# Placing of split queries and keys by quad of heads, and half of their projections moved into the row schedule

## What was changed

- The units of the first pair are placed by quad: 64 KB transfers (4 heads) instead of 128 KB (8 heads), all of quad 0 before quad 1, on the queues of SyncE and GpSimd. The weights' columns are ordered so that a quad lies in one half of the partitions.
- The four units of the second pair leave `INTRO` and become items of the row schedule, in `ps_m`. ScalarE makes their first part and a copy, GpSimd the rest of the split (a subtraction, a copy and a subtraction); all are placed by SyncE's queue.
- The projections of the values stand among the first rows instead of ahead of them; the first score follows row unit 12, as before.
- The input `x_t` comes in four loads with a semaphore each, `wqk` in three; the zeros of `causal` are set by GpSimd instead of loaded (512 KB become 64 KB). The loads of `wout`, `x_rows` and `ffn` are issued behind placements.
- The first maxima are sent by ScalarE's queue instead of GpSimd's.

```diff
-PROJ = [("qk", g) for g in range(4)] + [("v", r) for r in range(VUNITS)] + [("qk", g) for g in range(4, 8)]
+EARLY = 4
+PROJ = [("qk", g) for g in range(EARLY)] + [("v", r) for r in range(VUNITS)]
...
+LATE_PROJECTIONS = [(0, 1, 8), (0, 1, 13), (1, 0, 2), (1, 1, 1)]
...
                 if i == TURN_LAG and (j or c):
                     items.append(("turn", j if c else j - 1, 1 - c))
+                if (j, c, i) in LATE_PROJECTIONS:
+                    items.append(("qk", EARLY + LATE_PROJECTIONS.index((j, c, i))))
                 items.append(("unit", j, heads, qt))
...
-INTRO = [("qk", 0), ("qk", 1), ("qk", 2), ("qk", 3), ("v", 0), ("v", 1), ("row", 0), ("v", 2), ("row", 1), ("row", 2),
-         ("v", 3), ("row", 3), ("row", 4), ("qk", 4), ("row", 5), ("row", 6), ("qk", 5), ("row", 7), ("row", 8),
-         ("qk", 6), ("row", 9), ("row", 10), ("qk", 7), ("row", 11), ("row", 12), ("sums", 0)]
+INTRO = [("qk", 0), ("qk", 1), ("qk", 2), ("qk", 3), ("row", 0), ("row", 1), ("v", 0), ("row", 2), ("row", 3),
+         ("row", 4), ("v", 1), ("row", 5), ("row", 6), ("row", 7), ("v", 2), ("row", 8), ("row", 9), ("row", 10), ("v", 3),
+         ("row", 11), ("sums", 0), ("row", 12)]
...
+        POOL_TERMS = [2, 3]
+        PLACED = [16 * 2 * (len(TERMS) - POOL_TERMS[0]), 16 * 2 * (len(TERMS) - POOL_TERMS[1]), 16 * 2 * len(TERMS)]
+        POOL_PLACED = [16 * 2 * n for n in POOL_TERMS]
+        def place_early(eng, g, j, i):
+
+            _, c, which = QKUNITS[g]
+            to = ks if which else qs
+            done = pool_placed[j][c] if pool_places(g, j, i) else placed[j][c]
+            half = P // 2
+            eng.dma_start(to[i:TROWS:len(TERMS), c, j * QUAD:(j + 1) * QUAD, :],
+                          parts[j * half:(j + 1) * half, g, TERMS[i][which], :]).then_inc(done, 16)
...
             for c in range(CHUNKS):
-                sp.dma_start(x_t[:, c, :, :], x_t_d[:, c, :, :]).then_inc(x_t_loaded[c], 16)
+                for k in range(KC):
+                    sp.dma_start(x_t[:, c, k, :], x_t_d[:, c, k, :]).then_inc(x_t_loaded[c][k], 16)
             sp.dma_start(wv[:, :, :], wv_d).then_inc(wv_loaded, 16)
-            for kind, i in INTRO:
-                if kind == "qk":
-                    place(i)
-                    if i == 3:
-                        sp.dma_start(x_rows[:, :, :], x_rows_d).then_inc(x_rows_loaded, 16)
-                        sp.dma_start(ffn[:, :], ffn_d).then_inc(ffn_loaded, 16)
-            for j in range(QUADS):
+            for g in range(EARLY):
+                place_first(g, 0)
+            sp.dma_start(wout[:, :, :], wout_d).then_inc(wout_loaded, 16)
+            sp.dma_start(wqk[:, 2:4, :, :], wqk_d[:, 2:4, :, :]).then_inc(wqk_loaded[2], 16)
+            for g in range(EARLY):
+                place_first(g, 1)
+            place_second(4)
+            send_max(sp, 0, 1)
+            place_second(5)
+            place_second(6)
+            send_max(sp, 1, 0)
+            place_second(7)
+            sp.dma_start(x_rows[:, :, :], x_rows_d).then_inc(x_rows_loaded, 16)
+            sp.dma_start(ffn[:, :], ffn_d).then_inc(ffn_loaded, 16)
+            for j in range(1, QUADS):
                 send_max(sp, j, 1)
...
+            pool.memset(causal[:, 0:SEQ - P], 0.0).then_inc(zeros_made, 1)
...
+            def split_late(g):
+
+                pool.wait_ge(whole_kept, g - EARLY + 1)
                 pool.tensor_tensor(rest[:, g % 2, :], rest[:, g % 2, :], parts[:, g % 4, 0, :],
                                    ALU.subtract).then_inc(rest_done, 1)
-                if g == MAX_SENT_BEFORE:
-                    send_max(pool, 0, 0)
+                pool.wait_ge(rest_done, g + 1)
+                pool.tensor_copy(parts[:, g % 4, 1, :], rest[:, g % 2, :]).then_inc(mid_done, 1)
                 pool.wait_ge(mid_done, g + 1)
                 pool.tensor_tensor(parts[:, g % 4, 2, :], rest[:, g % 2, :], parts[:, g % 4, 1, :],
                                    ALU.subtract).then_inc(lo_done, 1)
...
+            split_late(EARLY)
             for j in range(QUADS):
                 for st, (c, kt) in enumerate(STEPS):
+                    if j == 0 and st in (3, 5, 7):
+                        split_late(EARLY + (3, 5, 7).index(st) + 1)
...
+            def high_late(g):
+
+                c = QKUNITS[g - EARLY][1]
+                made = ps_m[:, ROWS.index(("qk", g)) % 2, 0, :]
+                act.wait_ge(qk_made, g + 1)
+                for j in range(2):
+                    act.wait_ge(placed[j][c], PLACED[j])
+                    act.wait_ge(pool_placed[j][c], POOL_PLACED[j])
+                act.activation(parts[:, g % 4, 0, :], made, ACT.Copy).then_inc(hi_done, 1)
+                act.wait_ge(lo_done, g - 1)
+                act.activation(rest[:, g % 2, :], made, ACT.Copy).then_inc(whole_kept, 1)
...
-            act.dma_start(wqk[:, 0:2, :, :], wqk_d[:, 0:2, :, :]).then_inc(wqk_loaded[0], 16)
+            for i in range(2):
+                act.dma_start(wqk[:, i, :, :], wqk_d[:, i, :, :]).then_inc(wqk_loaded[i], 16)
             act.dma_start(ident[:, :], const_d[:, 0:P]).then_inc(const_loaded, 16)
-            act.dma_start(causal[:, :], const_d[:, P:P + SEQ]).then_inc(const_loaded, 16)
-            act.dma_start(wqk[:, 2:4, :, :], wqk_d[:, 2:4, :, :]).then_inc(wqk_loaded[1], 16)
-            act.dma_start(wout[:, :, :], wout_d).then_inc(wout_loaded, 16)
-
+            act.dma_start(causal[:, SEQ - P:SEQ], const_d[:, P:2 * P]).then_inc(const_loaded, 16)
...
+                if g < EARLY:
+                    to = proj_bank(PROJ.index(("qk", g)))
+                    if g >= 2:
+                        pe.wait_ge(rest_done, g)
+                else:
+                    to = ps_m[:, ROWS.index(("qk", g)) % 2, 0, :]
+                pe.wait_ge(wqk_loaded[which if pair == 0 else 2], 16)
                 for k in range(KC):
-                    last = pe.matmul(proj_bank(u), wqk[:, 2 * pair + which, k, :], x_t[:, c, k, :],
+                    pe.wait_ge(x_t_loaded[c][k], 16)
+                    last = pe.matmul(to, wqk[:, 2 * pair + which, k, :], x_t[:, c, k, :],
                                      start=(k == 0), stop=(k == KC - 1))
```

More of the change, by code:

```diff
@@ L61 @@
          [((h,), qt) for qts in ((4, 7), (5, 6)) for h in range(QUAD) for qt in qts]]
-MAX_SENT_BEFORE = 5
 TURN_LAG = 2
@@ L119, in row_cost @@
 def row_cost(item):
+    if item[0] == "qk":
+        return 0
     return 300 if item[0] == "turn" else sum(70 + (item[3] + 1) * P for _ in item[2])
@@ L163, with taken_by_vector @@
 PV_AT = [end + (PV_LAG if end < WIDE_FROM + WIDE else WIDE_LAG) for end in range(QUAD, QUADS * NSC + 1, QUAD)]
+def taken_by_vector(k):
+    return sum(r[0] != "qk" for r in ROWS[:k + 1])
 def last_unit_index(j, c):
@@ L275, in proj_bank @@
             return ps_s[:, u % PROJ_BANKS, :] if u % PROJ_BANKS < BANKS else ps_o[:, :]
-        x_t_loaded = [sem(f"x_t_loaded{c}") for c in range(CHUNKS)]
-        wqk_loaded = [sem(f"wqk_loaded{i}") for i in range(2)]
+        x_t_loaded = [[sem(f"x_t_loaded{c}{k}") for k in range(KC)] for c in range(CHUNKS)]
+        wqk_loaded = [sem(f"wqk_loaded{i}") for i in range(3)]
+        zeros_made = sem("zeros_made")
         wv_loaded = sem("wv_loaded")
@@ L295, in attention @@
         lo_done = sem("lo_done")
-        placed = [[sem(f"placed{i}{c}") for c in range(CHUNKS)] for i in range(2)]
-        pool_placed = [sem(f"pool_placed{c}") for c in range(CHUNKS)]
+        placed = [[sem(f"placed{i}{c}") for c in range(CHUNKS)] for i in range(3)]
+        pool_placed = [[sem(f"pool_placed{i}{c}") for c in range(CHUNKS)] for i in range(2)]
         o_sent = [sem(f"o_sent{j}") for j in range(QUADS - 1)]
@@ L314, in attention @@
         scaled = sem("scaled")
[L315 to L325, removed]
-            to = ks if which else qs
-            done = pool_placed[c] if pool_places(g, i) else placed[pair][c]
-            eng.dma_start(to[i:TROWS:len(TERMS), c, pair * PAIR:(pair + 1) * PAIR, :],
-                          parts[:, g % 4, TERMS[i][which], :]).then_inc(done, 16)
+        POOL_TERMS = [2, 3]
@@ new lines, in attention, with pool_places @@
+        PLACED = [16 * 2 * (len(TERMS) - POOL_TERMS[0]), 16 * 2 * (len(TERMS) - POOL_TERMS[1]), 16 * 2 * len(TERMS)]
+        POOL_PLACED = [16 * 2 * n for n in POOL_TERMS]
+        def pool_places(g, j, i):
+            part = TERMS[i][QKUNITS[g][2]]
+            if j == 0:
+                last_high = max(n for n, term in enumerate(TERMS) if term[QKUNITS[g][2]] == 0)
+                return part == PARTS - 1 or i == last_high
+            return part > 0
+        def place_early(eng, g, j, i):
+            _, c, which = QKUNITS[g]
+            to = ks if which else qs
+            done = pool_placed[j][c] if pool_places(g, j, i) else placed[j][c]
+            half = P // 2
+            eng.dma_start(to[i:TROWS:len(TERMS), c, j * QUAD:(j + 1) * QUAD, :],
```

(107 more changed lines are left out.)

## The computation

```python
qkv = jnp.einsum('bsd,ndh->bnsh', x, W_qkv)
q, k, v = jnp.split(qkv, 3, axis=-1)
attn = jnp.einsum('bnqh,bnkh->bnqk', q, k) * scale
mask = -10000000000.0 * (1.0 - jnp.tril(jnp.ones((S, S))))
attn = jax.nn.softmax(attn + mask, axis=-1)
out = jnp.einsum('bnqk,bnkh->bnqh', attn, v).reshape(B, -1, S)
x = _layernorm(x + jnp.einsum('bds,nhd->bsd', out, W_out))
...
h = jnp.einsum('bspm,pmd->bspd', jnp.einsum('bsd,pdm->bspm', x_mixed, W1) + b1, W2) + b2
idx = jnp.argmax(jnp.tanh(x_mixed @ Wo1 + bo1) @ Wo2 + bo2, axis=-1)
x = _layernorm(x + _layernorm(x + collapsed, gamma, beta))
```

## The kernel as it stood

| | |
|---|---|
| Time, median of 3 runs | 256.97 us (255.69 to 257.37) |
| The profiled execution | 255.31 us, span of its slowest core 253.6 us |
| Spans of the 8 cores | 236.8 to 253.6 us |
| Busy in the span | PE 219.3 us (86%), DVE 162.4 (64%), ACT 128.6 (51%), POOL 67.1 (26%) |
| Chain that ended last | PE 72%, DVE 12%, ACT 5%, DMA 4%, issue 3% |
| DMA packets | 13962, 15.35 MB |

### Profiler output for the unedited kernel

How to read it: one execution, slowest core, us unless ns; L and a number is a source line. 1 busy time by engine, 2 the same in 40 slices (tenths; PEclk the granted TensorE clock), 3 DMA queues, 4 the chain that set the end, 5 groups by cost and what they waited for, 6 DMA issues and landing times.

```text
span 253.6 us, 3633 instructions; the slowest of 8 cores (236.8 to 253.6 us)
## 1 busy us (share of the span) xinstructions
PE 219.3 (86%) x1166; PEld 105.7 (42%) x1166; DVE 162.4 (64%) x459; ACT 128.6 (51%) x284; POOL 67.1 (26%) x103
## 2 busy tenths in 40 slices
PE   6595999979899999999999999899417899998950
PEld 5244653423233343333333232222116786877730
DVE  3043177896877677867758676016598359587985
ACT  1044024452376667767668667698308863323120
POOL 0062005720202112023431134314834311112133
PEclk9689588875888888888888888888865899999995
DMA  6849983760000002010030100221100000001011
GB/s 135 300 129 237 289 265 106 206 189 0 2 5 0 0 3 48 6 44 0 0 50 6 41 4 0 45 54 39 25 18 1 3 0 0 21 3 41 1 63 43
DMA packets 13962, 15.35 MB, mean 61 GB/s; under 512 B 4449, under 2 KB 11841, under 8 KB 13684
## 3 DMA queue, kind: packets, MB, share of 16 engines
q1 hardware_dynamic: 12705, 12.48, 19.1%
q10 hardware_dynamic: 726, 1.47, 1.9%
q0 software_dynamic: 512, 1.16, 1.9%
HBM read 6.26 MB, written 1.15 MB: 29 GB/s over the span
## 4 chain that ended last, share of the span: by engine, by line
PE 72%; DVE 12%; ACT 5%; DMA 4%; issue 3%; POOL 1%; SPq 1%; POOLq 0%; DVEq 0%; ACTq 0%
PE ps_o L750 18%; PE ps_s L773 14%; PE ps_m L717 13%; PE ps_h L1293 6%; DVE shown L587 5%; PE ps_s L673 5%; PE ps_y L1333 4%; DMA wqk<-wqk_d 3%; PE ps_s L685 3%; PE ps_t L1333 2%; PE ps_o L673 2%; PE ps_m L773 1%; ACT probs L553 1%; PE ps_k L1318 1%; PE ps_m L726 1%
## 5 line engine op out<-in xcount | busy, mean ns | idle before, releaser
L587 DVE CUSTOM_DVE_ANT_0 shown<-ps_m,causal 128x640 bf16<-128x640 f32 (+3 forms) x96 | 81.2, 888 | 27.1 <-PE ps_m L717 26.2
L553 ACT ACTIVATE probs<-ps_s 128x512 f32<-128x512 f32 (+3 forms) x171 | 77.4, 499 | 40.4 <-PE ps_s L773 37.9
L717 PE MATMUL ps_m<-ks,qs 96*128 96x512 bf16 (+3 forms) x192 | 54.9, 383 | 5.9 <-issue 3.3
L773 PE MATMUL ps_s<-qs,ks 99*128 99x512 bf16 (+3 forms) x171 | 53.9, 376 | 0.2 <-ACT probs L553 0.2
L750 PE MATMUL ps_o<-probs,vq 128*32 128x512 f32 (+3 forms) x384 | 48.2, 583 | 1.1 <-ACT o_sb L518 0.6
L482 POOL TENSOR_SCALAR_AFFINE_SELECT probs<-probs 128x512 f32<-128x512 f32 x32 | 20.3, 635 | 96.0 <-ACT probs L553 95.9
L773 PEld LDWEIGHTS ps_s<-qs,ks 99*128 99x128 bf16 x171 | 16.5, 105 | 47.8 <-ACT probs L553 34.9
L717 PEld LDWEIGHTS ps_m<-ks,qs 96*128 96x128 bf16 x192 | 18.7, 109 | 26.6 <-issue 13.3
L1293 PE MATMUL ps_h<-xm,ffn_weights 128*128 128x256 f32 (+1 forms) x100 | 23.9, 383 | 0.9 <-DVE xm L1133 0.9
L1293 PEld LDWEIGHTS ps_h<-xm,ffn_weights 128*128 128x128 f32 x100 | 17.9, 219 | 3.4 <-DVE xm L1133 1.3
L673 PE MATMUL ps_s<-x_t,wqk 128*128 128x512 f32 x24 | 15.1, 782 | 4.2 <-DMA wqk<-wqk_d 4.2
(11 more groups left out here) (110 smaller groups left out, 241.9 us busy)
## 6 DMA issues: line engine op xcount, KB each, us to landing
qs<-parts SPq DMA_DIRECT2D x20, 128.0 KB, 2.4
ks<-parts SPq DMA_DIRECT2D x20, 128.0 KB, 2.8
ffn_weights<-ffn_d SPq DMA_DIRECT2D x1, 1555.0 KB, 10.5
x_t<-x_t_d SPq DMA_DIRECT2D x2, 512.0 KB, 8.6
x_rows<-x_rows_d SPq DMA_DIRECT2D x1, 1024.0 KB, 6.1
heads_in<-o_sb SPq DMA_DIRECT2D x12, 64.0 KB, 2.5
sums_in<-inverse_d SPq DMA_DIRECT2D x3, 256.0 KB, 3.4
wqk<-wqk_d ACTq DMA_DIRECT2D x2, 256.0 KB, 9.7
```

The lines of the kernel that those rows point to most:

```text
L553: act.activation(probs[:, (NST * j + st) % PB, h, 0:width], score_bank(n)[:, 0:width], ACT.Exp, scale=SCALE)\
L587: taken = dve.tensor_tensor_reduce(out=shown[:, k % 2, i * CHUNK:i * CHUNK + width], in0=unit[:, i * CHUNK:i * CHUNK + width], in1=causal[ ...
L717: return pe.matmul(out, qs[0:TROWS, c, j * QUAD + h, q], ks[0:TROWS, kc, j * QUAD + h, 0:wide], start=start, stop=stop)
L773: pe.matmul(score_bank(n)[:, 0:width], ks[0:MROWS, kt // CT, j * QUAD + h, kt % CT * P:(kt % CT + 1) * P], qs[0:MROWS, c, j * QUAD + h, of ...
```

## Timing with the edit

Faster: a run takes 4.5% less time than it did.

| | before | after |
|---|---|---|
| First comparison: median (lowest to highest) | 256.67 us (255.69 to 257.37), 4 runs | 244.48 us (244.20 to 244.72), 4 runs |
| Its ratio, 95% interval | | 0.9549 (0.9502 to 0.9596) |
| Spans of the 8 cores in the profiled execution | 236.8 to 253.6 us | 238.0 to 242.7 us |
| TensorE busy, slowest core | 219.3 us | 199.4 us, x1166 matmuls in both |
| **Second comparison, in turn on one chip: median** | 241.32 us, 17 runs | 245.88 us, 6 runs |

The two comparisons don't agree: going by its times, before ran in a slower state in all four runs of the first comparison, with a lower granted clock on part of its cores, as its profiled execution (255.31 us) shows it, and the ratio of the second comparison leaves out its one run in that state (257.08 us).

What follows compares the result with a forecast made beforehand. TensorE was taken as the bound from about 75 us, with gains only in its earlier idle time: 2 + 3.3 + 1.5 = 6.8 us, less 1 us, so 257.0 - 5.8, about 251 us, between 246 and 256.5.

Steps and rivals of the forecast that it cites:

- The clock as a constant: Whole kernel: the forecast started from 257.0 us as the time before and had no term for the clock.
- Half the bytes of the first loads: Ahead of the first projection: half the bytes per load and 448 KB fewer zeros save 2 of 8.24 us waiting.
- The placement: Ahead of the first row: quad 0 needs half the placed bytes, so the 3.30 us wait goes entirely.
- The first score 9 us earlier: Ahead of the first score: four projections of 2.3 us leave that stretch, so it comes about 9 us earlier.
- Late projections fill idle time of TensorE: Among the rows: deferred projections need nothing of VectorE and fill 1.5 us of TensorE's idle 2.6 us.
- Splits and big loads: GpSimd's late splits, three operations of about 1.16 us ahead of masks, and 2.5 MB loads in quad 0's scores cost 1 us.
- The other side: Late splits and big loads delay masks and maxima, 3 us at four places: 262 us; slower by over 1%, chance 0.11.

## Looking back

### Why the prediction was wrong

The main cause of the measured 256.67 to 244.48 us is TensorE's granted clock, not time that the new schedule saves. In the profiled execution of before (255.31 us), six of the eight cores were granted 0.81, a level between the two of 1.2 and 2.4 GHz, which set in between 22 and 36 us and lasted, but for short stretches at half clock, until about 182 us; they ended at 251.7 to 253.6 us; its other two cores kept 1.00 through the dense part and ended at 236.8 and 237.9 us. No core of the changed kernel was at 0.81. When both kernels were timed in turn on one chip, 16 runs of before without the 0.81 took 240.58 to 241.92 us, and one with it on cores 0 to 3 took 257.08 us. The medians there are 241.32 us for before and 245.88 us for the changed kernel: with no core at 0.81 in either, the change costs 1.9% (1.6 to 2.3%). The first comparison is thus about 15.3 us that before lost to the clock (256.67 - 241.32), less the 3.2 us by which the changed kernel's 244.48 stands above 241.32; the two comparisons are different occasions, so these two figures are rough. That all four runs of before in the first comparison had the 0.81 rests on their times alone, 255.69 to 257.37 us, as only the profiled execution has a recorded clock.

That the kernel came out faster, as forecast, is then no success of the prediction's sum: none of its gains shows as a shorter time at equal clock. Whether the change had a part in keeping the 0.81 away in the first comparison (by the times, four runs of four of before had it, none of four of the changed kernel) is not shown.

The Trainium skill, page "TensorE: Matmul & The Clock Gate", section "Part 1: The HAM clock gate", tells of a peak-current limit that takes a whole die to 13/16 of its clock, 81.2%, once a third core of it runs dense matmuls, and holds it while the load lasts. The level agrees with the 0.81 here. Its reach doesn't: cores 4 and 5 kept 1.00 while 6 and 7 of the same die had 0.81, and elsewhere two cores out of eight had it. Nor does its rule for when it comes: in a profiled execution of before all eight cores kept 1.00 between 75 and 100 us, with TensorE busy for 24.11 to 24.28 of 25 us, and by the mean clocks no core was at 0.81 in 56 of 59 runs of it. The measurement decides.

Point by point:

- **The clock as a constant.** The prediction read durations off a core at 0.81, took its 257 us as the kernel's own time, and had no term for the clock. The list of cores showed two at 0.93 on average, which were 16 us faster with the same program. This is the step that failed: its sum gave 251 us, and the time fell to 244.5, by the 15.3 us of the clock less what the change costs.
- **Half the bytes of the first loads: 2 us.** Right in part. The first load took 8.48 us in the chain after 8.24 before. At equal clock core 0 could start two matmuls at 5.8 us, but then waited 2.5 us for the second half of `x_t`. Over the eight cores the four first projections ended on average at 18.7 us in before and at 16.9 us in the changed kernel without its pauses, 1.8 us earlier; with the pauses in both kernels the difference is 0.9 us (22.3 and 21.5 us).
- **The placement: 3.3 us.** Placing did get shorter. From the end of the four projections to the first row it took 6.9 to 9.5 us on the cores of before and 1.4 to 5.3 us in the changed kernel without pauses. But the wait isn't gone by that alone: there the first row of core 0 still stood 2.9 us for a placement, since no projections of values stand in front of it any more. The wait is gone in the changed kernel as it is, and the first row comes 5.5 us earlier (20.4 instead of 25.9 us), because the diff has a second wait that the prediction overlooked: two pauses of 1.4 us between the projections. Without them the changed kernel took 242.2 us, 0.4% above before, so they cost about 3.6 us, most of the 1.9% (each kernel against its own runs of before). The same pauses put into before cost nothing (0.9964): they took the place of the placement's wait, which fell from 3.6 and 4.4 us on two of its cores to nothing and 0.4.
- **The first score 9 us earlier.** It came 6.2 us earlier with the pauses (47.3 to 41.1 us), 9.8 us without them (37.5 us). The 9 us are the four late projections alone, at 2.3 us each as read at 0.81; at 1.00 they take 7.7 us together. With the 2 and the 3.3 us of its own sum the prediction should have said 14 us.
- **Late projections fill idle time of TensorE: 1.5 us.** Wrong, and at equal clock this step took back all that the earlier start had won; the pauses then turned the sign. The deferred work came back whole: TensorE was busy on it for 9.6 us, against 7.7 us for the same 16 matmuls of before, because one unit ran at half clock. From the first score to the last row core 0 took 104.0 us instead of 94.3, with TensorE busy for 6.8 us more and idle for 3.0 us more: 6.2 us won were followed by 9.7 us lost. What was overlooked is that the late units had been filling idle time where they stood. With them gone from between the first row and the first score, and two units of the values (3.6 us) there instead, that stretch took 20.7 us instead of 21.4, since TensorE now waited 4.1 us in it for VectorE's maxima instead of 1.5. Behind the score a late unit holds one of the two buffers of `ps_m` until ScalarE has copied it twice, 0.60 and 0.50 us, and TensorE waited 1.3 us for these copies.
- **Splits and big loads: 1 us against.** The masks that stand behind GpSimd's splits held TensorE for 0.5 us. Two of the three operations were there in before too, and the new middle one takes 0.61 us, not 1.16. The loads, moved late, were no cost: with them early again the changed kernel took 252.3 us, 4.4% above before.
- **The other side.** The prediction's way to a slower kernel named masks and maxima held back. At equal clock the kernel is slower, by 4.6 us, but by the pauses and by late work that fills no idle time.

What stays open: why the 0.81 comes. Before had it by its times in 4 of 4 runs of the first comparison, then in 2 of 13, 1 of 17, 0 of 12 and 0 of 17; before with two pauses in 5 of 5 and 5 of 13, beside the 2 of 13 and the last 0 of 17. The changed kernel as it is had none in 10 runs. So a kernel's pattern of work may shift how often it comes, but no run here shows what in it does. Three guesses found no support: pauses in the run of f32 projections don't prevent it, an unbroken run of them in the new schedule brought it in one run of four, and large transfers beside the matmuls in none of four; runs this few can't rule out a small share. That the late units cost what they had saved is read from the traces; the kernel with them moved elsewhere wasn't tried.

### What to carry to other kernels

Look at the clock of every core before reading a duration: where two cores of the same execution are 16 us faster with the same program, the difference is the clock's, and a change is judged only against runs with the same clock. Work deferred out of the start returns later in full, so it gains only if it fills idle time there, and it loses the idle time that it filled where it stood. A wait that is free in front of a longer one becomes a cost as soon as the longer one is removed.

### What the hardware showed that was not expected

- A clock of 0.81 that falls on groups of two neighbouring cores: 0 to 3 with 6 and 7 in one execution, 0 to 3 in three, two pairs in one, and a single pair in others (each of the four pairs at least once), while the other cores did the same work at 1.00.
- Once there it stayed, and came back after a stretch of half clock. Core 3 of before: granted clock is the third number from the end.

```profile
22.00:25.00 3.00, 0.48 (x3) 0.08 (x1) 0.00 (x0) 0.60 (x1) 0.00 (x0) 0.86 1.08 231
32.00:50.00 18.00, 17.48 (x54) 8.24 (x53) 13.37 (x37) 6.94 (x13) 7.89 (x8) 0.81 0.64 187
56.00:62.00 6.00, 5.92 (x26) 2.16 (x25) 3.90 (x11) 1.26 (x3) 0.63 (x1) 0.50 0.07 18
64.00:75.00 11.00, 10.49 (x64) 3.22 (x61) 9.73 (x30) 6.72 (x14) 1.01 (x2) 0.81 0.02 4
```

- Halving the first transfers let TensorE start at 5.8 us instead of 9.3 us on core 0, and then wait 2.5 us for the second half, until 9.4 us.
